# When GpSimd adds its column sums: on arrival of the data, or on a signal of VectorE

## The diff under test

A new semaphore, `one_stream`. VectorE raises it twice per tile of the first step: when it has drained before it reads the logits, and when it has drained before the segment maxima. GpSimd's addition of chunk 0 of tile i waits for the first signal of tile i, that of chunk 1 for the second, both beside the wait for the chunk's arrival. The second step, where GpSimd has no work, is as before.

```diff
+        one_stream = sem("one_stream")
@@ gpsimd
                 for b in range(2):
                     half = slice(b * HALF, (b + 1) * HALF)
                     pool.wait_ge(a_in[0][b], 16 * (i + 1))
+                    pool.wait_ge(one_stream, 2 * i + b + 1)
                     pool.tensor_tensor(csum[:, half, :], csum[:, half, :],
                                        a32[:, b, :].rearrange("p (t c) -> p t c", t=HALF),
                                        ALU.add).then_inc(col_done, 1)
@@ vector
             def take_logits(s, i):
 
-                v.drain()
+                if s == 0:
+                    v.drain().then_inc(one_stream, 1)
+                else:
+                    v.drain()
                 for c in range(NLC):
```

## The program it belongs to

```python
S = S + eye(n)
Rf = S / clip(S.sum(axis=1, keepdims=True), 1e-12)
Rb = S / clip(S.sum(axis=0), 1e-12)[:, None]      # column sums
for s in range(2):
    A = _adj_from_feats(Xa, W1, W2, W3)           # softmax of Q W2 K^T, cut to the top 90% of its mass
    Xf = Rf @ Xf;  Xb = Rb @ Xb;  Xa = A @ Xa
    Z = Z + (Xf @ U1[s] + Xb @ U2[s] + Xa @ U3[s])
```

## The kernel as it stood

| what | value |
|---|---|
| time, median of 3 runs | 4835.0 us (4830.11 to 4837.34) |
| profiled execution, span | 4827.5 us |
| VectorE (DVE) busy | 3931.0 us, 81% |
| TensorE (PE) busy | 2910.7 us, 60% |
| ScalarE (ACT) busy | 1160.8 us, 24% |
| GpSimd (POOL) busy | 220.3 us, 5% |
| chain that ended last | DVE 56%, PE 23%, DVEq 11%, issue 9% |
| mean granted TensorE clock | 0.786 |

### Profiler output for the unedited kernel

How to read it: one execution, slowest core, us unless ns; L and a number is a source line. 1 busy time by engine, 2 the same in 40 slices (tenths; PEclk the granted TensorE clock), 3 DMA queues, 4 the chain that set the end, 5 groups by cost and what they waited for, 6 DMA issues and landing times.

```text
span 4827.5 us, 65059 instructions
## 1 busy us (share of the span) xinstructions
PE 2910.7 (60%) x21374; PEld 2122.9 (44%) x21374; DVE 3931.0 (81%) x7934; ACT 1160.8 (24%) x1173; POOL 220.3 (5%) x66
## 2 busy tenths in 40 slices
PE   2445555555555354656565556656565439999999
PEld 1333333344343222433333333334343338888888
DVE  4788888888888659988888888888888777767755
ACT  2222222322222221221212121212122112223333
POOL 0111111111111000000000000000000000000000
PEclk9877767777777676778777877777777769999999
DMA  3111111221111100001010101010010203335555
GB/s 121 57 59 59 59 59 59 67 74 63 59 59 59 60 19 18 29 32 35 26 34 26 34 26 37 22 37 29 30 34 32 102 29 120 120 120 163 169 186 181
DMA packets 124449, 314.40 MB, mean 65 GB/s; under 512 B 12160, under 2 KB 71040, under 8 KB 124288
## 3 DMA queue, kind: packets, MB, share of 16 engines
q1 hardware_dynamic: 124288, 312.85, 19.8%
HBM read 241.24 MB, written 61.34 MB: 63 GB/s over the span
## 4 chain that ended last, share of the span: by engine, by line
DVE 56%; PE 23%; DVEq 11%; issue 9%; ACT 1%; DMA 1%; SPq 0%; ACTq 0%
DVE dump L676 12%; DVE cand L814 5%; DVE pb L810 4%; DVE pb L755 4%; DVE dump L780 3%; DVE pb L896 2%; PE acc L1282 2%; PE acc L1284 2%; PE acc L1283 2%; PE acc_z L1282 2%; PE acc_z L1284 2%; PE acc_z L1283 2%; DVE srt L823 2%; DVE e L878 2%; DVE hist L795 2%
## 5 line engine op out<-in xcount | busy, mean ns | idle before, releaser
L676 DVE SCALAR_TENSOR_TENSOR dump<-e,hist 128x3327 f16<-128x3327 f32 x156 | 575.1, 3686 | 12.7 <-issue 0.4
L1217 PE MATMUL lg<-k_h,q_s 128*128 128x512 f16 (+1 forms) x364 | 195.7, 538 | 604.5 <-DVE e L583 593.5
L528 ACT ACTIVATE pb<-e 128x1664 f16<-128x1664 f32 x104 | 165.4, 1590 | 1261.2 <-DVEq L880 889.9
L1282 PE MATMUL acc<-m0h,a_h 128*128 128x257 f16 (+1 forms) x1352 | 371.6, 275 | 110.5 <-DVE m0l L1044 105.7
L1157 PE MATMUL acc_p<-m0h,pt 128*128 128x256 f16 x1352 | 389.6, 288 | 50.4 <-ACTq L476 50.4
L1158 PE MATMUL acc_p<-m0l,pt 128*128 128x256 f16 x1352 | 386.7, 286 | 0.0
L1159 PE MATMUL acc_p<-m0h,pt 128*128 128x256 f16 x1352 | 386.2, 286 | 0.0
L1284 PE MATMUL acc<-m0h,a_l 128*128 128x257 f16 (+1 forms) x1352 | 369.9, 274 | 0.0
L1283 PE MATMUL acc<-m0l,a_h 128*128 128x256 f16 x1352 | 368.6, 273 | 0.0
L1217 PEld LDWEIGHTS lg<-k_h,q_s 128*128 (+1 forms) x364 | 44.4, 122 | 718.5 <-DVE e L583 684.3
L1282 PE MATMUL acc<-wide,a_h 128*128 128x512 f16 (+1 forms) x1014 | 349.0, 344 | 8.2 <-DVE wide L1107 8.2
(11 more groups left out here) (261 smaller groups left out, 7556.9 us busy)
## 6 DMA issues: line engine op xcount, KB each, us to landing
a<-adj_t SPq DMA_DIRECT2D x104, 832.0 KB, 4.5
e<-adj_t SPq DMA_DIRECT2D x52, 832.0 KB, 4.4
da_h<-a_h SPq DMA_DIRECT2D x52, 416.0 KB, 7.3
da_l<-a_l SPq DMA_DIRECT2D x52, 416.0 KB, 8.7
a_h<-da_h SPq DMA_DIRECT2D x52, 416.0 KB, 3.3
a_l<-da_l SPq DMA_DIRECT2D x52, 416.0 KB, 3.9
a<-adj_n SPq DMA_DIRECT2D x26, 832.0 KB, 4.5
e<-adj_n SPq DMA_DIRECT2D x26, 832.0 KB, 4.6
```

Source lines behind the costliest of these rows:

```text
L676: v.scalar_tensor_tensor(dump[:, 0:N], e[:, 0:N], t, e[:, 0:N], ALU.is_gt, ALU.mult, accum_out=dst)
L1217: mm(lg[c % 3][:, 0:w], q_s[:, bass.ts(i, P)], k_h[:, c * LC:c * LC + w], start=True, stop=False)
L1282: mm(acc[:, 0:width], wh, mh, start=(pass_no > 1 and kt == 0), stop=False)
```

## Expected

The prediction took VectorE to set the pace of the first step's tiles. From 4835 us it subtracted the 158 us stall and added 5 us for tiles with less TensorE slack: 4682 us, range 4655 to 4735.

## Timing with the edit

New time over old: 0.9673, so faster.

| | before | after |
|---|---|---|
| time, median | 4836.0 us (4 runs, 4830.11 to 4837.34) | 4676.5 us (4 runs, 4675.23 to 4678.64) |
| ratio | 1 | 0.9673, 95% interval [0.9661, 0.9684] |
| profiled execution: span | 4827.5 us | 4673.4 us (its own time 4675.23 us) |
| VectorE busy | 3931.0 us | 3773.1 us |
| TensorE busy | 2910.7 us | 2908.3 us |

A forecast was written before the change was run, and what follows sets the result against it.

The forecast's parts named there:

- VectorE sets the pace of a tile in the first step: First step: TensorE, finished with a tile's products, waits 11.4 us per tile for VectorE's flag; DMA and ScalarE wait too.
- The stall is 158 us: First step: two tiny VectorE instructions per tile wait for GpSimd's additions, 87.3 + 83.0 us against 12 us if free.
- Reads and maxima with one input are not held up: Logit reads and segment maxima: one-input VectorE work runs unhindered beside GpSimd's additions, as a 0.21 us instruction did.
- GpSimd's 3.7 us fit into the 4.5 us of the logit reads and the 4.35 us of the maxima: Each stretch just covers one addition if GpSimd starts within some 0.5 us of the signal.
- Later loads and write-backs cost nothing: Second load and queued write-backs go out after the maxima, some 20 us before the next exponential needs them; counted as nothing.
- A reserve of 5 us for tiles in which TensorE has less slack: First step: TensorE's slack falls from 11.4 to about 5 us a tile; 5 us added for tiles with less.
- The rival: Logit reads and maxima may stall 3.7 us each, late write-backs hold ScalarE 1 us a tile: about 4855 us; slower: 0.04.

## Looking back

### Why the prediction was right

The main cause: while GpSimd adds two SBUF operands, VectorE doesn't run an instruction that reads two SBUF inputs, and the other way round; the one that comes second stands still until the first has ended. In the kernel before, both additions of a tile fell among VectorE's mass passes, and two instructions of a few numbers each stood for them, 3.49 us and about 3.2 us instead of 0.16. That was 158.2 us over the first step; the change moved the additions beside reads and maxima with one input, where nothing waits, and the kernel fell by 159.5 us, from 4836.0 to 4676.5 us (ratio 0.9673 [0.9661, 0.9684]). Forecast was 4682 us.

- *VectorE sets the pace of a tile in the first step.* Right: VectorE's busy time fell by 157.9 us and the time by as much. TensorE's wait for the flag that VectorE gives behind the search was 11.4 us a tile before and is 4.9 us after; forecast was about 5.
- *The stall is 158 us.* Right. It was read from the tiny instructions: what is paid for GpSimd stands in the duration of a 128x2 addition, not in idle time. After, the two groups are down by 75.0 and 83.2 us. With the additions left out altogether the kernel took 4673.6 us, so there was nothing more to win from them.
- *Reads and maxima with one input are not held up.* Right, and this was the step with the least evidence: one instruction of 0.21 us that ran inside an addition (it has one tensor input, and besides it a value per partition). After, a logit read takes 0.69 us as before, and a maximum 411 ns as before, with GpSimd working beside them.
- *GpSimd's 3.7 us fit into the 4.5 us of the logit reads and the 4.35 us of the maxima.* Right, by 0.56 us at the maxima: the addition ends at 642.01 and the next two-input instruction starts at 642.57.
- *Later loads and write-backs cost nothing.* Right, but who needs them first was misread: the prediction named the next exponential, and it is ScalarE's split of the next tile's adjacency. In the changed kernel's tile at 605 to 657 us, the second load was issued at 642.24, 25 us behind the first, and the last write-back at 644.81; the slowest such load of the step landed 5.8 us after its issue and the slowest write-back 7.5, and the splits began at 655.99 and 657.5. So about 5 us were left, not some 20. ScalarE's exponentials wait for the negated maximum as before (401.2 us over both steps before, 402.7 after), and the profile of the first step shows no wait of ScalarE for a transfer in either kernel.
- *A reserve of 5 us for tiles in which TensorE has less slack.* Not needed; it is nearly all of the distance between 4682 and 4676.5 us.
- *The rival*, that reads and maxima stall as well and the time is about 4855 us, is refuted by the same durations, 0.69 us and 411 ns.

That the kind of neighbour decides, and not the waiting or a better spread of the transfers, was shown by moving the signals alone. With both some microseconds later, ahead of two-input work, the kernel took 4869.0 us: a scan of 24 numbers stood 3.74 us, and the splits of a chunk pair 6.89 us instead of 3.69. With the second signal one instruction earlier, ahead of a two-input pass, it took 4766.1 us: the pass grew from 3.69 to 7.16 us, 90.4 us in all. With the first signal left out, so that only the addition of chunk 1 waited for one, it took 4751.2 us, since GpSimd's in-order queue put both additions behind one signal and the second outlasted the maxima. With the additions left out and the loads as early as before, it took 4673.6 us.

One thing stays open. Every two-input instruction that a trace shows beside an addition had both inputs in SBUF, so whether one with a single input in SBUF and the other in PSUM would stand as well was not measured.

The Trainium skill, "SBUF — State Buffer", section "Who interferes with whom", says that a VectorE instruction with two SBUF inputs contends with a GpSimd instruction that reads SBUF. The four traces in which the two met agree, with mean stalls of 3.0 to 3.5 us for additions of 3.7 us; in the changed kernel they don't meet, and no instruction beside an addition is longer than without it. Its section "SBUF: two separate sides" in the same page says that whichever starts first gets the shared pair for the whole instruction; the pass that began 0.02 us behind the addition and took 7.17 us bears that out.

### What to carry to other kernels

Where a tiny VectorE instruction takes microseconds in the profile, look for a GpSimd instruction that ends with it: the wait is inside the duration, and such an addition can cost the critical VectorE nearly its whole length, here 3.0 to 3.5 us of 3.7. Look for stretches in which VectorE reads one SBUF input, or PSUM, for longer than the addition lasts, and let VectorE signal them at their start, one signal for each addition: of the 160 us gained, 90 were lost again where one signal came an instruction early, and 75 where one addition had no signal of its own. Leaving GpSimd's work out once shows how much there is to win.

### What the runs showed of the hardware

- Who came first decided, by as little as 0.02 us. With a drain and the signal ahead of VectorE's long pass, GpSimd started at 611.16, and the pass, begun at 611.18, took 7.17 us; so it went in all 26 tiles (7.14 to 7.17 us). Where VectorE was first, GpSimd stood: in the kernel before, the addition begun at 735.09 beside a running pass took 4.68 us instead of 3.70.
- With the signals later, VectorE stood about 0.8 us longer per tile ahead of the cut, where it loads a register from `flag_i`. The load itself got slower by that much: the median is 1.13 us in the first step, against 0.30 us in the changed kernel (duration in ns, shortest/median/longest; with the signals later first, then the changed kernel):

```profile
L874 DVEq TENSOR_LOAD <-flag_i x24: 1032/1130/1406, 193.6 to 1547.1; - x24
L874 DVEq TENSOR_LOAD <-flag_i x26: 302/304/551, 186.5 to 1470.9; - x26
```

  In that stretch the queue had just issued the last late write-back, and its next two issues, the rows of the result of attention, took 0.92 and 0.82 us:

```profile
604.33 0.33 SPq L288 DMA_DIRECT2D da_h<-a_h  x1
...
604.76 1.07 SPq L289 DMA_DIRECT2D da_l<-a_l  x1
...
606.11 0.92 SPq L301 DMA_DIRECT2D dx_h<-r6h  x1
607.12 0.82 SPq L302 DMA_DIRECT2D dx_l<-r6l  x1
```

  In the changed kernel these two take 0.33 and 0.38 us:

```profile
700.54 0.33 SPq L301 DMA_DIRECT2D dx_h<-r6h  x1
...
700.97 0.38 SPq L302 DMA_DIRECT2D dx_l<-r6l  x1
```

  The slow issue of the write-back itself says nothing: in the changed kernel one takes 1.01 us at 644.81, with no register load near it. That the register load and the issues share something is a guess from this coincidence; it wasn't tested.
